# The second layer's attention by groups of four heads, with its scores computed by queries and by keys

**Trace summary.** The page is one execution under the profiler, slowest core; times in us unless marked ns, Lnnn a source line. Parts: engine busy times, 40 slices in busy tenths (PEclk is TensorE's granted clock), DMA queues, the critical chain, the costliest instruction groups (busy, mean ns, idle before and its releaser), DMA issues. The chain is left out here.

```text
span 1023.5 us, 18984 instructions
## 1 busy us (share of the span) xinstructions
PE 681.4 (67%) x6868; PEld 518.1 (51%) x6876; DVE 631.2 (62%) x1684; ACT 339.2 (33%) x767; POOL 368.4 (36%) x498
## 2 busy tenths in 40 slices
PE   1677877877654657898999770542786742786675
PEld 1266655655423445777777660421565631345454
DVE  3863666666496554777777535571545547695785
ACT  1744111111120445566666321210133321541331
POOL 1540343434321446454444154544215550030232
PEclk9889565676567776999999995566889785778896
DMA  2000000000000300310002051822274423000000
GB/s 50 0 1 1 2 3 3 3 2 3 1 12 25 48 4 2 85 32 10 5 8 67 24 158 54 136 62 75 73 188 138 123 74 97 1 1 1 5 17 19
DMA packets 66286, 41.23 MB, mean 40 GB/s; under 512 B 11888, under 2 KB 64192, under 8 KB 66208
## 3 DMA queue, kind: packets, MB, share of 16 engines
q1 hardware_dynamic: 62432, 32.43, 13.3%
q0 software_dynamic: 3776, 7.78, 2.2%
HBM read 26.72 MB, written 13.47 MB: 39 GB/s over the span
## 5 line engine op out<-in xcount | busy, mean ns | idle before, releaser
L1665 ACT ACTIVATE l1a_weights<-l1a_score,l1a_low_top 128x128 f32<-128x128 f32 (+1 forms) x256 | 89.6, 425 | 38.9 <-DVE l1a_low_top L1697 34.8
L1697 DVE TENSOR_REDUCE l1a_low_top<-l1a_score 128x2 f32<-128x512 f32 (+1 forms) x96 | 66.2, 690 | 58.6 <-PE l1a_score L1574 33.9
L1529 POOL TENSOR_TENSOR l1a_q_of<-l1a_q_rows,l_quad_of 128x1024 fp32r<-128x1024 f32 x32 | 59.8, 1893 | 37.6 <-ACT l1a_q_rows L1654 37.6
L1571 PE MATMUL l1a_score<-l1a_k_rows,l1a_q_of 128*128 128x128 f32 (+1 forms) x256 | 53.2, 313 | 23.3 <-ACT l1a_weights L1665 12.0
L1720 DVE COPY l1a_weightsT<-l1a_flip 128x512 f32<-128x512 f32 x96 | 65.4, 682 | 0.9 <-PE l1a_flip L1609 0.7
L1209 POOL DMA_INDIRECT l_done<-l2e_done,l2r_rows x47 | 45.1, 960 | 56.9 <-DVE l2e_done L2412 45.5
L1609 PE MATMUL l1a_flip<-eye,l1a_weights 128*128 128x128 f32 x384 | 59.1, 278 | 0.8 <-issue 0.2
L1571 PEld LDWEIGHTS l1a_score<-l1a_k_rows,l1a_q_of 128*128 128x128 f32 x256 | 38.3, 201 | 38.7 <-ACT l1a_weights L1665 22.1
L1609 PEld LDWEIGHTS l1a_flip<-eye,l1a_weights 128*128 128x128 f32 x384 | 47.1, 144 | 3.1 <-issue 0.8
L1192 POOL DMA_INDIRECT l_rows<-l2r_sent,l2r_slot x32 | 30.7, 960 | 45.7 <-POOLq L2035 20.2
L802 POOL TENSOR_TENSOR l0s_shared<-l0s_own,l0s_grown 128x512 f32<-128x512 f32 x16 | 17.2, 1072 | 80.5 <-ACT l0s_grown L792 80.5
(11 more groups left out here) (524 smaller groups left out, 1974.6 us busy)
## 6 DMA issues: line engine op xcount, KB each, us to landing
l2e_wgu<-in_l_wgu SPq DMA_DIRECT2D x47, 128.0 KB
l1e_w<-in_l_w SPq DMA_DIRECT2D x46, 128.0 KB
l_rows<-l2r_rows SPq DMA_DIRECT2D x1, 3055.0 KB, 19.5
l2e_wd<-in_l_wd SPq DMA_DIRECT2D x47, 64.0 KB
l2r_rows<-l_rows SPq DMA_DIRECT2D x3, 780.0 KB, 7.3
l2e_mixed<-l_done SPq DMA_DIRECT2D x8, 256.0 KB, 4.8
l_rows<-l1r_rows SPq DMA_DIRECT2D x1, 1483.5 KB, 12.0
l1r_rows<-l_rows SPq DMA_DIRECT2D x3, 387.0 KB, 4.3
```

The source lines that it names most:

```text
L1529: nc.gpsimd.tensor_tensor(q_of[i][:, 4 * g:4 * g + 4, :], rep(q_rows[:, g, :], 1, 4), rep(lat.quad_of[:, 0, 0:4], 2, L), ALU.mult).then_in ...
L1571: nc.tensor.matmul(bank[:, n * width:(n + 1) * width], q_of[i][:, h, tile * P:(tile + 1) * P], k_rows[i][:, h // 4, 0:width], start=n == 0 ...
L1665: last = nc.scalar.activation(weights[s % 2][:, n * width:(n + 1) * width], score[s % 2][:, n * width:(n + 1) * width], ACT.Exp, bias=low_ ...
L1697: nc.vector.tensor_reduce(low_top[:, s % 2, 0:len(heads)], score[s % 2][:, :].rearrange("p (h k) -> p h k", k=key_tiles * P), AX.X, ALU.ma ...
```

**Timings so far.**

| what | before |
|---|---|
| time, median of 3 runs (lowest, highest) | 1027.02 us (1025.09, 1030.44) |
| time of the profiled execution, its span | 1025.22 us, 1023.5 us |
| first score of this attention, last score begins | 390.9 us, 571.2 us |
| last projection begins, last division (DVE) begins | 578.0 us, 578.9 us |
| busy between 440 and 460 us | PE 18.92, PEld 15.78, DVE 15.12, ACT 12.48, POOL 12.18 us |
| granted clock of TensorE from 380 to 400, 400 to 420, 420 to 580 us | 0.50, 0.91, 1.00 |

**Reference program.**

```python
scores = jnp.einsum('bhqd,bhkd->bhqk', q, k) * scale
causal = jnp.triu(jnp.full((t, t), -jnp.inf, dtype=scores.dtype), k=1)
attn = jax.nn.softmax(scores + causal, axis=-1)
ctx = jnp.einsum('bhqk,bhkd->bhqd', attn, v_c)
out = jnp.einsum('bhtd,od->bhto', ctx, W_O)
```

**Change tried.** The entries are taken in 32 groups (8 entries of 4 groups of 4 heads), each in two half steps of two heads. Queries and keys of four heads lie in four groups of 32 partitions, and a product uses the 32 rows of its head, so no masked copies of the queries are made. Scores are made twice. By queries (queries on the partitions, with the causal mask) they only go to VectorE's maximum, five groups ahead; the first ten half steps take turns on three pairs of PSUM banks, the later ones share one pair. By keys (keys on the partitions) they are made again, the negated maxima, turned and split in two float32r parts, are added by a product, and one exponential of 2 x 384 columns gives weights that lie ready for the sums, without a transpose. The weights of later keys in the diagonal blocks are zeroed after the exponential, by a selection on GpSimd for the first half step and by a minimum with a drawn mask on VectorE for the second. The loops over pairs of entries are written out. The route's first step moves ahead of the first maxima on VectorE. The allocations, the ordering of row preparation, and the copies are cut below.

```diff
-        score = [ps(f"score{i}", [P, CH]) for i in range(2)]
-        flip = [ps(f"flip{i}", [P, CH]) for i in range(2)]
-        ctx_ps = ps("ctx_ps", [P, TPB, 4, P])
-        out_ps = ps("out_ps", [P, TPB, D + H])
-        rows_ps = ps("rows_ps", [P, CH])
+        by_query, by_key = ps("by_query", [P, 2, CH]), ps("by_key", [P, 4, CH])
+        ctx_ps, side = ps("ctx_ps", [P, CH]), ps("side", [P, CH])
...
+    GROUPS = 4 * B
+    AHEAD = 5
+    WIDE = 3 * P
+        pairs = (by_query[:, :, :], by_key[:, 0:2, :], by_key[:, 2:4, :])
+        EARLY = 2 * AHEAD
+        def pair_of(unit):
+            return pairs[unit % 3] if unit < EARLY else pairs[0]
...
             @block.gpsimd
+                for k in range(GROUPS):
+                    b, g = divmod(k, 4)
+                    at = 2 * k
+                    pool.wait_ge(exped, at + 1)
+                    nc.gpsimd.affine_select(out=own_keys(at), in_=own_keys(at), compare_op=ALU.is_ge, fill=0.0, base=0,
+                                            pattern=[[0, 2], [0, TPB], [1, P]], channel_multiplier=-1).then_inc(selected, 1)
...
             @block.tensor
+                def of_queries(k, s):
...
+                    back = 3 if unit < EARLY else 1
+                    if unit >= back:
+                        pe.wait_ge(topped, unit - back + 1)
...
+                    def mask(a):
+                        nc.tensor.matmul(bank[:, a, P:WIDE], core.eye16[:, :], causal[:, 0:2, :], start=True, stop=False,
+                                         skip_group_check=True)
+                    def second(a):
+                        rows = row_tile(2 * (1 - s) + a)
+                        nc.tensor.matmul(bank[:, a, 0:L], q[rows, g, P:L], kk[rows, g, :], start=False, stop=False, skip_group_check=True)
+                    def first(a):
+                        rows = row_tile(2 * (1 - s) + a)
+                        return nc.tensor.matmul(bank[:, a, L:WIDE], q[rows, g, 0:P], kk[rows, g, 0:P], start=False, stop=True, skip_group_check=True)
+                def of_keys(k, s):
...
+                    if k:
+                        pe.wait_ge(exped, 2 * k + s - 1)
...
+                    def second(a):
+                        rows = row_tile(2 * s + a)
+                        nc.tensor.matmul(by_key[:, 2 * s + a, 0:P], kk[rows, g, P:L], q[rows, g, P:L], start=True, stop=False, skip_group_check=True)
+                    def first(a):
+                        rows = row_tile(2 * s + a)
+                        nc.tensor.matmul(by_key[:, 2 * s + a, P:WIDE], kk[rows, g, 0:P], q[rows, g, :], start=False, stop=False, skip_group_check=True)
+                    def lower(a):
+                        rows = row_tile(2 * s + a)
+                        return nc.tensor.matmul(by_key[:, 2 * s + a, 0:WIDE], pick_top[rows, g, :], topT[b % 2][rows, :], start=False, stop=True,
+                                                skip_group_check=True)
+                def step(k, s):
+                    if k + AHEAD < GROUPS:
+                        query_mask, query_second, query_first = of_queries(k + AHEAD, s)
+                        for a in range(2):
+                            query_mask(a)
+                    key_second, key_first, key_lower = of_keys(k, s)
+                    if k + AHEAD < GROUPS:
+                        for a in range(2):
+                            key_second(a)
+                            query_second(a)
+                        for a in range(2):
+                            key_first(a)
+                            last = query_first(a)
+                        last.then_inc(query_made, 1)
...
+                    for a in range(2):
+                        last = key_lower(a)
+                    last.then_inc(key_made, 1)
+                def sums(k):
+                    pe.wait_ge(selected, k + 1)
+                    pe.wait_ge(capped, k + 1)
...
             @block.scalar
+                def exponent(k, s):
+                    at = 2 * k + s
+                    act.wait_ge(key_made, at + 1)
+                    if at >= 4:
+                        act.wait_ge(summed, (at - 4) // 2 + 1)
+                    nc.scalar.activation(weights[at % 4][:, :, :], by_key[:, 2 * s:2 * s + 2, 0:WIDE], ACT.Exp).then_inc(exped, 1)
...
             @block.vector
+                def find_tops(k, s):
+                    b, g = divmod(k, 4)
+                    heads = slice(4 * g + 2 * (1 - s), 4 * g + 2 * (1 - s) + 2)
+                    dve.wait_ge(query_made, 2 * k + s + 1)
+                    nc.vector.tensor_reduce(tops[b % 2][:, heads, :], pair_of(2 * k + s)[:, :, 0:WIDE].rearrange("p a (r k) -> p a r k", k=P),
+                                            AX.X, ALU.max).then_inc(topped, 1)
+                def cap_late(k):
+                    at = 2 * k + 1
...
+                    dve.wait_ge(exped, at + 1)
+                    nc.vector.tensor_tensor(own_keys(at), own_keys(at), rep(rep(cap[:, :], 1, TPB), 1, 2), ALU.min).then_inc(capped, 1)
...
+                for k in range(GROUPS):
+                    b, g = divmod(k, 4)
+                    if g == 3 and b + 1 < B:
+                        join_tops(b + 1)
+                    for s in range(2):
+                        if k + AHEAD < GROUPS:
+                            find_tops(k + AHEAD, s)
+                        if s == 0 and k:
+                            cap_late(k - 1)
+                        if g == 3 and s == 0 and b + 1 < B:
+                            keep_tops(b + 1)
+                    if k == 0:
+                        route.start_tiles(order, totals)
+                        route.place(order, earlier)
+                    if k == 1:
+                        route.name_tiles(order)
+                    if g == 1 and b:
+                        finish(b - 1)
```

More of the change, by code:

```diff
@@ new lines, in l1_attention @@
+        cap = sb("cap", [P, P])
+        ctx_sb = [sb(f"ctx{i}", [P, 4, L]) for i in range(2)]
+        rsum, part = sb("rsum", [P, TPB, H]), sb("part", [P, TPB, D])
+        by_query, by_key = ps("by_query", [P, 2, CH]), ps("by_key", [P, 4, CH])
+        ctx_ps, side = ps("ctx_ps", [P, CH]), ps("side", [P, CH])
+        earlier, totals = ctx_ps[:, L:L + NT * E1], ctx_ps[:, L + NT * E1:L + 2 * NT * E1]
+        out_ps = side[:, 0:TPB * (D + H)].rearrange("p (t d) -> p t d", t=TPB)
+        halved, low_ready, v_staged = core.sem("l1a_halved"), core.sem("l1a_low_ready"), core.sem("l1a_v_staged")
@@ L1538, in _, with take_rest @@
[L1538 to L1542, removed]
+                order = Order(pool, pool_order)
+                def take_rest(b):
+                    pool.wait_ge(halved, b)
+                    rest(nc.gpsimd, lat.low[b % 2][:, :, :], lat.rows_of(b), lat.high[b % 2][:, :, :]).then_inc(low_ready, 1)
+                nc.gpsimd.memset(top_wide[:, :, :, :].bitcast(F32), 0.0).then_inc(wide_zeroed, 1)
@@ new lines, in _ @@
+                order.then(nc.gpsimd.memset(pick_rows[:, :], 0.0))
+                take_rest(1)
+                for j in range(4):
+                    for at in (0, 4):
+                        order.then(nc.gpsimd.affine_select(out=pick_rows[:, :], in_=pick_rows[:, :], compare_op=ALU.not_equal, fill=1.0,
+                                                           base=-32 * j - at, pattern=[[-1, 4]], channel_multiplier=1))
+                pool.nop().then_inc(picks_drawn, 1)
+                take_rest(2)
@@ L1555, in set_rows_out @@
                                                 start=False, stop=True)
                     last.then_inc(rows_made, 1)
[L1558 to L1587, removed]
-                    last.then_inc(summed, 1)
@@ L1590, in project @@
[L1590 to L1595, removed]
-                    last.then_inc(out_made, 1)
[L1598 to L1611, removed]
-                        if first and s == 4:
-                            route.count(pe, earlier, totals)
-                        if s in ROUNDS and not last_one:
-                            r = ROUNDS.index(s)
-                            if r == 0:
-                                pe.wait_ge(low_ready, b + 1)
-                            pe.wait_ge(rows_taken, (b + 1) * 4 + r)
-                            set_rows_out(b + 1, r, rows_ps)
-                        if s % 2:
-                            if s == 1 and not first:
-                                sums(b - 1, 1 - i, STEPS - 1)
-                                pe.wait_ge(ctx_taken, b * 2 - 1)
-                            if s in (3, 5) and not first:
-                                project(b - 1, (3, 5).index(s))
-                            if s > 1:
-                                sums(b, i, s - 2)
-                            sums(b, i, s - 1)
@@ L1630, in _ @@
-                for r, bank in enumerate(first_banks):
-                    set_rows_out(0, r, bank)
-                scores(0, 0, 0, first=True)
-                scores(0, 0, 1, first=True)
```

(210 more changed lines are left out.)

158 lines of the change are left out of this document (59 added, 99 removed).

**Predicted.** A ring of waits, no full engine, bounds the second layer's attention: 17 us start, 113 us for 27 groups, 13 us last half steps, 3 us end, 146 in place of 188 us, giving 985 us, 8 in 10 between 955 and 1,022.

**After the run.** The kernel now needs 0.73% more time.

The changed kernel takes 1030.5 us (median; 1025.09 to 1046.4), the kernel before 1024.16 us (1017.94 to 1030.44) in the same comparison: a ratio of 1.0073, 95% interval 1.0047 to 1.0099. It is slower, by less than one per cent, where 985 us was forecast. Executions of this one kernel spread from 1025.09 to 1051.47 us, and the lines here come from a slow one of them, 1045.76 us with a span of 1044.0 us and a mean granted clock of 0.718, in a later set of four whose median was 1040.93 us against 1025.58 us for the kernel before.

The account below looks back on a forecast made before the run.

Parts of the forecast that it names:

- a half step of 2.1 us throughout: Second layer's attention, each two-head half step: VectorE's maximum 1.0 us plus TensorE's 1.1 us, in turn.
- TensorE's share: In each half step, two masks and eight products, 256-column ones 0.12 us apart, with the last one's latency about 1.1 us.
- The way to the other side: TensorE, idle every half step and on 32 rows, gets half clock: half step 3.2 us, about 1,045 us; slower 0.12.
- TensorE's longest idle before the scores: In the kernel before, second layer's attention: 34.1 us of TensorE idle that ended with an exponential.
- the ring: Scores by queries: TensorE writes one bank pair only after VectorE's maxima, VectorE waits in turn; 2.1 us a half step.

**Why the prediction was wrong.**

The kernel became 0.7% slower because TensorE was granted half clock for some two thirds of the stage, which made it the pacer. Filling one wait per entry with 14 products that nothing uses, and changing nothing else, took the kernel from 1040.93 to 1008.06 us, below the 1025.58 us of the kernel before; its slowest execution, 1014.17 us, is faster than all of the unfilled kernel's (1025.09 us at the least). A second, smaller cause is that the forecast left out work that comes once per entry, so that the stage is longer than forecast at full clock too.

In the forecast's own terms: it gave 17 us to the first ten half steps, 113 us to the next 54 (27 groups of two) and 16 us to the rest, 146 us in all. In the profiled execution of the changed kernel these took 19.0, 175.1 and 20.4 us (215 us by these rows), and with the one wait filled 19.0, 137.0 and 22.8 us (179 us). So of the 62 us by which the 54 half steps ran over, 38 went with the wait filled and 24 stayed.

- *The step that failed: a half step of 2.1 us throughout, which took TensorE's products at the full clock's spacing.* The prediction gave VectorE's maximum 1.0 us and TensorE's share 1.1 us, and sized the latter by 256-column products that followed each other by 0.12 us in the kernel before, where the clock was 1.00 from 420 us on. In the changed kernel they follow each other by 0.21 us wherever the clock is 0.50, and a half step is 2.65 to 3.03 us with TensorE busy without a gap. At full clock the same half steps are 1.89 us, better than assumed.
- *The way to the other side was named and thought unlikely.* It said half clock, a half step of 3.2 us and 1,045 us, with a chance of slower of 0.12. Half clock is what came, but the reason given, that TensorE idles in every half step and works on 32 rows at a time, does not bring it by itself: with the one wait filled the clock held at 1.00 through the same products on 32 rows and the same small waits. Nor is a half step 3.2 us; that the 54 of them, with all that comes once per entry, averaged 3.24 us (175.1 / 54) is luck. The Trainium skill says in "TensorE: Matmul & The Clock Gate", section "What's actually happening", that "the default state is throttled, and activity releases the throttle"; the trace agrees in part, with 0.50 at the start of the stage and 1.00 behind each projection in the middle, but TensorE's spans were also without a gap from 480 to 495 us while the clock stayed at 0.50.
- *What lets the clock fall.* Once per entry the maxima go from VectorE to ScalarE (two roundings), back to VectorE and then to TensorE, and TensorE stood 1.82 us in that chain, beside waits of 0.2 to 0.5 us in the half steps around it. Filling that wait alone kept the clock at 1.00 from 440 to 520 us; turning the maxima half a step later did the same without any added work (1010.15 us). Further products in the half steps as well gained nothing more that can be measured (1006.65 us). The prediction counted the exchange nowhere except in the first entry. The 34.1 us that it called TensorE's longest idle before the scores is the sum of 53 waits; it named no longest wait of the new loop.
- *Two terms of the ring were left out.* They are seen at full clock. Around the exchange one maximum follows the other by 3.6 us in place of 1.89 (472.64 to 476.25 us). The projection, 2.23 us on TensorE, and VectorE's division stretch another pair to 4.4 us: with the wait filled, the maxima before and after them began at 472.24 and 476.60 us. So an entry at full clock is 8 x 1.89 + 1.7 + 2.5 = 19.3 us by these rows, and 19.7 us from exchange to exchange (461.92 to 481.62 us), where 8 x 2.1 = 16.8 us was forecast. Over 27 groups, 6.75 entries, that is 20 of the 24 us by which the 54 half steps ran over with the wait filled; in the rest of them the clock was at half (up to 420.7 us and again near 540 us). Adding 20 us to 985 us gives 1,005 us, near the 1006.65 to 1010.15 us of the kernels with a held clock; that it comes so near is in part chance, since their first and last half steps ran over too and their stage began 2 to 8 us earlier than before.
- *What held.* The copies, the transposes and the masks are gone, VectorE's maximum is 0.955 us (forecast 1.0), the exponential 0.81 us (0.9), GpSimd's selection of 0.74 us and VectorE's minimum of 0.68 us lie beside the ring, and what is gained or lost in the stage reaches the end: 444.6 us follow it in the kernel before, 444.1 us in the changed one, and 438 to 442 us in the three kernels that tested the cause.

Left open: why the changed kernel's median was 1030.5 us in one set of runs and 1040.93 us in the next; how much of the fall is owed to the smaller waits before and behind the long one, since they were only ever filled together with it; why the clock, once at half, stayed there for some 15 us of TensorE work without a gap, for which no run changed the products (of 32 rows or of 128); and what the stage would take with full clock from its first product.

**What to carry to other kernels.**

A change that thins out TensorE's work has to be priced at both of its clock levels: ask where the longest wait of the new loop lies, and what an iteration takes at half clock. Where a granted clock below 1.00 stands beside a TensorE that is busy without a gap, as here, do not take it at once for a TensorE limit to be cured by less work; look just ahead of the fall for a wait and move it beside other work, or fill it to test the cause. And a ring's period must hold what occurs once per entry, not only what occurs in every step.

**What the runs showed of the hardware.**

Added work made the kernel faster: 98 products of 256 columns that nothing reads, 14 ahead of each of seven exchanges (1.70 us of TensorE at full clock), gave back 33 us (1040.93 to 1008.06 us). The fall did not need a gap of many microseconds: one wait of 1.82 us with waits of 0.2 to 0.5 us around it stood ahead of it in the middle entries. A busy TensorE is not a sign of full clock: its spans filled 4.00 of 4.00 us at 0.50. The Trainium skill tells of another kernel, in "TensorE: Matmul & The Clock Gate", section "A second HAM failure mode: psum-queue depth-cycling", where small idle stretches between groups of products made the clock swing between its two levels; this trace shows such a swing too, with 0.50, 1.00 and 0.50 again within one entry, though here filling the one long wait stopped it. Products on 32 rows in four different row groups start together: two of 128 and two of 256 columns began between 472.08 and 472.09 us.
